# AdaLN attention and expert block: the first half-key scores ahead of the second half's splits, query work moved forward

## The chip, the cores and the metric

One Trainium2 chip, eight cores. Every core runs the same program on its own rows of the input, with no exchange between cores. The metric is the device time of one execution in microseconds, that of the slowest core.

## What is computed

One block on x of 1 x 1024 x 256, cut to what matters here:

```python
mod = (silu(c) @ wmod).reshape(1, 6, 1, -1)        # sa, ca, ga, sb, cb, gb
h = layernorm(x) * (1 + ca) + sa
q, k, v = split(h @ Wqkv + bqkv, [256, 320])       # 16 query heads, 4 key groups, 16 wide
prob = softmax(einsum('bqhd,bkhd->bhqk', q, k) / 16)
x = x + ga * (einsum('bhqk,bkhd->bqhd', prob, v) @ Wout + bout)
h = layernorm(x) * (1 + cb) + sb
x = x + gb * moe(h)                                # 8 experts of 256, top 2 by a router
```

The gates ga and gb are first kept at least 0.25 from zero. The second layer norm's shift sb and scale 1 + cb are `shift_b` and `scale_b` in the kernel.

## The kernel before

Each core owns 128 query tokens (tile 0 of a rotated x) and makes keys and values for all 1024 tokens, that is 8 tiles of 128. The tiles are worked in two halves of four. For a half, TensorE transposes the normalised rows (`transpose_half`), VectorE and ScalarE apply the modulation to one 128-row block each (`modulate`), and TensorE projects keys and values (`project_half`). The query projection, for tile 0 alone, stands between `transpose_half(1)` and `project_half(1)`.

Scores need more precision than one rounded operand has. So keys and queries are split into a rounded high part and the remainder: ScalarE writes the high parts (`key_high`, `query_high`), VectorE subtracts to get the low parts (`key_low`, and for the queries a loop at line 654, which the change makes a function `query_low`), and TensorE transposes the packed blocks (`key_rows`, `query_rows_for_max`). ScalarE, and for one block VectorE (line 659), then copies the transposes out of PSUM (`query_operand`, `key_operand`).

Scores are made twice. The first time, with tokens in the partitions, `half_scores(n, half)` gives 512 scores of head n, and VectorE's `half_max` (line 668) takes their maximum. Three PSUM banks rotate here. After the maxima of both halves of heads 0 and 1, `split_shift` (lines 702 to 707) writes them into the packed queries and `shift_rows` transposes these again; the second time (`unit_scores`, line 956) the scores come out already shifted, and ScalarE takes the exponential (line 475). The table `BETWEEN` says which other work TensorE puts between two such steps; `mod_b_scales` (step `scale`) is the first of it. It multiplies out the columns of `w_mod_b` for `scale_b`; those for `shift_b` are made ahead of the first scores (line 827 both times).

Each engine runs its own list in the written order and waits on semaphores; an instruction that waits holds everything behind it on its engine. GpSimd does memsets, the power for the layer norm, and the preparation of the expert biases (lines 336 to 347; the last is a subtraction on 8 partitions). SyncE issues the loads. Of those of the expert weights the second waits for `xT_full` of both halves, the third for `q_full` and `kv_full`, the fourth for `kx_full`.

Of the kernel before, what the change touches and what calls it, by code (L numbers as in the profile page):

```python
# [16 lines left out]
P = 128  # L17
# [61 lines left out]
def adaln_block(nc, first, x, wmod_a, wmod_b, wqkv, rows, wout, rwt, bgu, bdown, wgu, wdown, out):  # L79

    with ExitStack() as ctx:
# [38 lines left out]
        def w_down(e):  # L120
# [89 lines left out]
        tanh_c, silu_step, silu_ready, mod_a_full, mod_a_ready, mod_b_full, mod_b_ready = map(  # L210
            sem, ("tanh_c", "silu_step", "silu_ready", "mod_a_full", "mod_a_ready", "mod_b_full", "mod_b_ready"))
# [99 lines left out]
        def _(pool):  # L311
            nc.gpsimd.memset(minus_half[:, :], -0.5).then_inc(half_ready, 1)
            nc.gpsimd.memset(b_gu_raw[:, :], 0.0).then_inc(bgu_zero, 1)
# [15 lines left out]
            for tp in range(PAIRS):  # L329
                inverse_deviation(tp, slice(2 * tp, 2 * tp + 2))  # L330
                if tp == PAIRS - 1:
                    nc.gpsimd.memset(qx[:, :, :, :].bitcast(F32), 0.0).then_inc(q_zero, 1)
# [68 lines left out]
        def _(act):  # L401
# [48 lines left out]
            modulate(1)  # L450
            act.wait_ge(q_zero, 1)
            act.wait_ge(qf_ready, 1)
            for g in range(G):
                query_high(g)
            key_high(1)
            query_operand(0)
            key_operand(0, 1)
# [103 lines left out]
        def _(dve):  # L561
# [81 lines left out]
            dve.wait_ge(rows_in, 16)  # L643
            dve.wait_ge(v_ones, 2)
            key_values(0)
            value_blocks(0)
            modulate(1)
            dve.wait_ge(q_full, 1)
            nc.vector.tensor_tensor(q_f[:, :], ps[:, 6, 0:D], rows_all[:, 0:D], ALU.add).then_inc(qf_ready, 1)
            key_low(0)  # L650
            for g in range(G):
# [5 lines left out]
            key_values(1)  # L657
            dve.wait_ge(kx_full, 1)
            nc.vector.tensor_copy(k_op[:, 0, 0:BLK], ps[:, 0, :]).then_inc(k_ready_dve, 1)
            key_low(1)  # L660
            value_blocks(1)
            dve.wait_ge(mod_b_full, 1)
            nc.vector.tensor_copy(shift_b[:, :], ps[:, 2, 0:C]).then_inc(mod_b_ready, 1)
# [45 lines left out]
            for n in range(HALF_FIRST):  # L709
                half_max(n, 0)  # L710
            for n in range(H):
# [7 lines left out]
                if n == HPG - 1:  # L719
                    dve.wait_ge(misc_full, misc_count(("scale",)))  # L720
                    nc.vector.tensor_scalar(scale_b[:, :], ps[:, 7, 0:C], 1.0, None, ALU.add).then_inc(misc_free, 1)
# [20 lines left out]
            dve.wait_ge(mod_b_ready, 1)  # L742
            dve.wait_ge(xT_full, HALVES + 1)
# [450 lines left out]
```

## Time and profile before

| | us |
|---|---|
| median of 3 runs (99.03 to 99.17) | 99.05 |
| the profiled execution | 98.94 |
| its slowest core's span (core 2; the others 94.3 to 96.7) | 97.2 |
| TensorE busy | 82.9 |
| VectorE busy | 62.9 |
| ScalarE busy | 48.6 |
| GpSimd busy | 42.8 |

The span is from the first to the last instruction of the slowest core; the execution's own time lies 1.7 us above it. Busy is the sum of an engine's instructions, and says nothing of whether another engine waited for them.

### The profile page before, as it was taken

How to read it: one execution, taken by the hardware profiler on the slowest of the kernel's cores; microseconds unless marked ns; L12 is line 12 of the kernel's file. 1: busy time of each engine (PE TensorE's matmuls, PEld its weight loads, DVE VectorE, ACT ScalarE, POOL GpSimd, SP SyncE). 2: the span in 40 equal slices, each digit the busy share in tenths (PEclk: the TensorE clock that was granted, in tenths of full speed). 3: DMA queues.
4: the chain of work that ended last, by engine and by line, in shares of the span. 5: the costliest groups of instructions: out<-in, count | busy, mean ns of one | idle time of the engine just before them, and what ended most of it. 6: DMA issues, size and time to landing. Idle time of an engine off the chain costs nothing.

```text
span 97.2 us, 1621 instructions; the slowest of 8 cores (94.3 to 97.2 us)
## 1 busy us (share of the span) xinstructions
PE 82.9 (85%) x525; PEld 63.4 (65%) x525; DVE 62.9 (65%) x170; ACT 48.6 (50%) x108; POOL 42.8 (44%) x46
## 2 busy tenths in 40 slices
PE   0670399999997999999999999994999999999970
PEld 0660499797985988555644546462898878688850
DVE  0243635799989889879998374787469494446221
ACT  5000401545467889989676989620132643328310
POOL 7320320699200478999999869596200000000000
PEclk9999999999999999999999999999999999999999
DMA  2699999964997800697000000000000000000001
GB/s 51 110 79 240 376 200 296 350 258 118 354 320 199 331 3 3 236 341 293 0 0 0 0 7 0 0 3 0 0 7 0 0 0 0 3 0 0 0 0 54
DMA packets 2648, 10.28 MB, mean 106 GB/s; under 512 B 440, under 2 KB 704, under 8 KB 1744
## 3 DMA queue, kind: packets, MB, share of 16 engines
q1 hardware_dynamic: 2640, 10.18, 34.0%
q8 instruction: 4, 0.07, 0.3%
q14 instruction: 4, 0.03, 0.1%
HBM read 10.05 MB, written 0.13 MB: 105 GB/s over the span
## 4 chain that ended last, share of the span: by engine, by line
PE 67%; DVE 11%; DMA 9%; ACT 7%; issue 2%; SPq 1%; DVEq 0%
PE ps L956 9%; DMA w_mod_a<-in_wmod_a 9%; PE ps L971 9%; PE ps L1119 7%; PE ps L924 5%; PE ps L827 4%; PE ps L1096 4%; PE ps L1097 4%; PE ps L1101 4%; PE ps L867 3%; PE ps L857 3%; DVE neg_half L668 3%; PE ps L833 2%; PE ps L981 2%; ACT probs L475 2%; DVE qx L654 2%
## 5 line engine op out<-in xcount | busy, mean ns | idle before, releaser
L668 DVE TENSOR_REDUCE neg_half<-ps 128x1 f32<-128x512 f32 x32 | 20.4, 684 | 2.4 <-PE ps L924 2.2
L475 ACT ACTIVATE probs<-ps 128x512 f32<-128x512 f32 (+1 forms) x40 | 19.2, 521 | 3.4 <-PE ps L956 3.0
L956 PE MATMUL ps<-queries,keys 128*128 128x512 f32 (+1 forms) x40 | 15.3, 417 | 0.2 <-ACT probs L475 0.2
L368 POOL TENSOR_TENSOR queries<-early,gu_high 128x512 fp32r<-128x512 f32 x8 | 10.8, 1372 | 2.4 <-DVE gu_high L692 2.4
L924 PE MATMUL ps<-keys,queries 128*128 128x512 f32 x32 | 11.5, 421 | 0.3 <-ACT queries L438 0.3
L833 PE MATMUL ps<-first_sb 128*128 128x128 f32 x48 | 8.4, 333 | 3.3 <-DMA first_sb<-in_first 3.3
L956 PEld LDWEIGHTS ps<-queries,keys 128*128 128x128 f32 x40 | 7.3, 188 | 6.0 <-issue 2.5
L325 POOL TENSOR_TENSOR rstd<-var_eps,minus_half 128x2 f32<-128x2 f32 (+1 forms) x5 | 3.7, 735 | 14.9 <-DVE var_eps L571 14.9
L833 PEld LDWEIGHTS ps<-first_sb 128*128 128x128 f32 x48 | 7.8, 244 | 3.4 <-DMA first_sb<-in_first 3.3
L971 PE MATMUL ps<-probs,v_op 128*32 128x256 f32 x128 | 9.6, 389 | 0.0
L368 POOL TENSOR_TENSOR gu_low_own<-gu_first,gu_high 128x512 fp32r<-128x512 f32 x4 | 5.1, 1283 | 9.0 <-ACT gu_high L489 9.0
L827 PE MATMUL ps<-silu_rep,w_mod_a 128*128 128x1 f32 x16 | 3.5, 351 | 4.5 <-DMA w_mod_a<-in_wmod_a 4.5
L539 ACT COPY probs<-ps 128x256 f32<-128x256 f32 x8 | 3.0, 372 | 7.8 <-PE ps L1110 7.7
L793 DVE SCALAR_TENSOR_TENSOR probs<-probs,ps 128x256 f32<-128x256 f32 x8 | 3.3, 417 | 5.4 <-ACT probs L532 5.4
L827 PEld LDWEIGHTS ps<-silu_rep,w_mod_a 128*128 128x128 f32 x16 | 3.5, 330 | 4.8 <-issue 4.8
L411 ACT ACTIVATE early<-x_sb,minus_mean,rstd 128x256 f32<-128x256 f32 x4 | 2.4, 599 | 8.2 <-DVE minus_mean L588 8.2
L924 PEld LDWEIGHTS ps<-keys,queries 128*128 128x128 f32 x32 | 5.8, 188 | 1.0 <-issue 0.5
L1096 PE MATMUL ps<-gu_high,keys 128*128 128x512 f32 x16 | 6.4, 401 | 0.0
L692 DVE CAST gu_high<-early 128x512 fp32r<-128x512 f32 x8 | 5.5, 736 | 0.0
L564 DVE BATCH_NORM_STATS2 stats<-x_sb 128x6 f32<-128x256 f32 x8 | 3.0, 417 | 3.8 <-DMA x_sb<-in_x 3.8
L971 PEld LDWEIGHTS ps<-probs,v_op 128*32 128x32 f32 x128 | 2.8, 108 | 4.0 <-ACT probs L475 2.1
L867 PEld LDWEIGHTS ps<-w_qkv,early 128*128 128x128 f32 x32 | 4.5, 224 | 1.1 <-ACT early L418 0.6
(141 smaller groups left out, 175.3 us busy)
## 6 DMA issues: line engine op xcount, KB each, us to landing
early<-in_wgu SPq DMA_DIRECT2D x3, 1024.0 KB, 5.8
x_sb<-in_x SPq DMA_DIRECT2D x4, 256.0 KB, 8.1
w_mod_b<-in_wmod_b SPq DMA_DIRECT2D x1, 1024.0 KB, 11.1
gu_first<-in_wgu SPq DMA_DIRECT2D x1, 1024.0 KB, 13.1
w_mod_b<-in_wdown SPq DMA_DIRECT2D x1, 1024.0 KB, 5.9
gu_first<-in_wdown SPq DMA_DIRECT2D x1, 1024.0 KB, 7.3
w_mod_a<-in_wmod_a SPq DMA_DIRECT2D x1, 512.0 KB, 9.0
w_qkv<-in_wqkv SPq DMA_DIRECT2D x1, 384.0 KB, 8.0
```

The lines of the kernel that those rows point to most:

```text
L368: nc.gpsimd.tensor_tensor(gu_low[e][:, c, :], w_gu[e // 2][:, e % 2, c, :], gu_high[:, e, c, :].bitcast(F32), ALU.subtract).then_inc(gu_lo, 1)
L475: nc.scalar.activation(probs[:, quad % PROB_BUFS, kt % 4, cols], ps[:, MAX_BANKS + n % SCORE_BANKS, cols], ACT.Exp, scale=1.0 / HD).then_i ...
L668: nc.vector.tensor_reduce(neg_half[:, n, half:half + 1], ps[:, at % MAX_BANKS, :], AXIS_X, ALU.max, negate=True).then_inc(max_done, 1)
L692: nc.vector.tensor_copy(gu_high[:, e, c, :], w_gu[e // 2][:, e % 2, c, :]).then_inc(gu_hi_dve, 1)
L827: last = nc.tensor.matmul(col, w[:, c, at:at + P], silu_rep[:, c, 0:1], start=(c == 0), stop=(c == C - 1))
L833: nc.tensor.matmul(ps[:, bank, 0:P], ident, ident, start=True, stop=True)
L867: last = nc.tensor.matmul(ps[:, 4 + half, at:at + 2 * KV], hT[:, c, t * P:(t + 1) * P], w_qkv[:, c, D:QKV], start=(c == 0), stop=(c == C - 1))
L924: nc.tensor.matmul(ps[:, at % MAX_BANKS, :], q_max[:, g, i, :], k_op[:, g // 2, half * BLK:(half + 1) * BLK], start=True, stop=True).then_ ...
L956: nc.tensor.matmul(ps[:, MAX_BANKS + n % SCORE_BANKS, cols], k_op[:, u // 2, kt * P:(kt + 1) * P], q_exp[:, u, heads, :].rearrange("p i t ...
L971: last = nc.tensor.matmul(ps[j * VW:(j + 1) * VW, 6, cols], v_op[:, 4 * part + j, u, :], probs[:, quad % PROB_BUFS, j, cols], start=(part ...
L1096: nc.tensor.matmul(ps[:, bank, :], h2_high[:, c, :], gu_high[:, e, c, :], start=False, stop=False)
L1119: last = nc.tensor.matmul(ps[:, 0, 0:D], actT[:, e % 2, c, :], w_down(e)[:, c, :], start=False, stop=(e == EXPERTS - 1 and c == IC - 1))
```

## The change

The first three scores over the first half of the keys stand ahead of the second half's key transposes, splits and value blocks, and `project_half(1)` stands behind the first query and key transposes. The query projection stands ahead of `transpose_half(1)`. ScalarE and VectorE treat the first of four query groups early and the other three later. The memset of the packed queries stands second in GpSimd's list. The columns of `shift_b` are no longer made ahead of the scores: `mod_b_scales` makes both.

```diff
@@ -310,6 +310,7 @@
         @block.gpsimd
         def _(pool):
             nc.gpsimd.memset(minus_half[:, :], -0.5).then_inc(half_ready, 1)
+            nc.gpsimd.memset(qx[:, :, :, :].bitcast(F32), 0.0).then_inc(q_zero, 1)
             nc.gpsimd.memset(b_gu_raw[:, :], 0.0).then_inc(bgu_zero, 1)
             nc.gpsimd.memset(b_gu[:, :].bitcast(F32), 0.0).then_inc(bgu_zero, 1)
             nc.gpsimd.memset(kx[:, :, :, 2, :].bitcast(F32), 0.0).then_inc(k_ones, 1)
@@ -328,8 +329,6 @@
             pool.wait_ge(half_ready, 1)
             for tp in range(PAIRS):
                 inverse_deviation(tp, slice(2 * tp, 2 * tp + 2))
-                if tp == PAIRS - 1:
-                    nc.gpsimd.memset(qx[:, :, :, :].bitcast(F32), 0.0).then_inc(q_zero, 1)
 
 
             pool.wait_ge(bgu_in, 2 * 16)
@@ -447,14 +446,15 @@
             normalise(2)
             normalise(3)
             key_high(0)
-            modulate(1)
             act.wait_ge(q_zero, 1)
             act.wait_ge(qf_ready, 1)
-            for g in range(G):
+            query_high(0)
+            modulate(1)
+            query_operand(0)
+            key_operand(0, 1)
+            for g in range(1, G):
                 query_high(g)
             key_high(1)
-            query_operand(0)
-            key_operand(0, 1)
             for slot in range(SLOTS):
                 key_operand(1, slot)
             for g in range(1, G):
@@ -640,27 +640,12 @@
                                         kx[:, tiles, :, 0, :].bitcast(F32), ALU.subtract).then_inc(k_lo, 1)
 
 
-            dve.wait_ge(rows_in, 16)
-            dve.wait_ge(v_ones, 2)
-            key_values(0)
-            value_blocks(0)
-            modulate(1)
-            dve.wait_ge(q_full, 1)
-            nc.vector.tensor_tensor(q_f[:, :], ps[:, 6, 0:D], rows_all[:, 0:D], ALU.add).then_inc(qf_ready, 1)
-            key_low(0)
-            for g in range(G):
+            def query_low(g):
                 at = rows_of(g)
                 dve.wait_ge(q_hi, g + 1)
                 nc.vector.tensor_tensor(qx[:, g, :, at + 3 * HD:at + 4 * HD],
                                         q_f[:, :].rearrange("p (i g d) -> p g i d", g=G, d=HD)[:, g, :, :],
                                         qx[:, g, :, at:at + HD].bitcast(F32), ALU.subtract).then_inc(q_lo, 1)
-            key_values(1)
-            dve.wait_ge(kx_full, 1)
-            nc.vector.tensor_copy(k_op[:, 0, 0:BLK], ps[:, 0, :]).then_inc(k_ready_dve, 1)
-            key_low(1)
-            value_blocks(1)
-            dve.wait_ge(mod_b_full, 1)
-            nc.vector.tensor_copy(shift_b[:, :], ps[:, 2, 0:C]).then_inc(mod_b_ready, 1)
 
             def half_max(n, half):
                 at = max_step(n, half)
@@ -706,8 +691,25 @@
                 dve.wait_ge(max_joined, 2 * step)
                 nc.vector.tensor_reduce(lo.bitcast(F32), max_parts[:, n, :], AXIS_X, ALU.add).then_inc(shift_lo, 1)
 
-            for n in range(HALF_FIRST):
-                half_max(n, 0)
+            dve.wait_ge(rows_in, 16)
+            dve.wait_ge(v_ones, 2)
+            key_values(0)
+            dve.wait_ge(q_full, 1)
+            nc.vector.tensor_tensor(q_f[:, :], ps[:, 6, 0:D], rows_all[:, 0:D], ALU.add).then_inc(qf_ready, 1)
+            key_low(0)
+            query_low(0)
+            modulate(1)
+            value_blocks(0)
+            dve.wait_ge(kx_full, 1)
+            nc.vector.tensor_copy(k_op[:, 0, 0:BLK], ps[:, 0, :]).then_inc(k_ready_dve, 1)
+            for g in range(1, G):
+                query_low(g)
+            key_values(1)
+            half_max(0, 0)
+            key_low(1)
+            half_max(1, 0)
+            value_blocks(1)
+            half_max(2, 0)
             for n in range(H):
                 if n >= HALF_FIRST:
                     half_max(n, 0)
@@ -718,7 +720,8 @@
                     split_shift(n // HPG + 2, n // HPG, 1)
                 if n == HPG - 1:
                     dve.wait_ge(misc_full, misc_count(("scale",)))
-                    nc.vector.tensor_scalar(scale_b[:, :], ps[:, 7, 0:C], 1.0, None, ALU.add).then_inc(misc_free, 1)
+                    nc.vector.tensor_copy(shift_b[:, :], ps[:, 7, 0:C]).then_inc(mod_b_ready, 1)
+                    nc.vector.tensor_scalar(scale_b[:, :], ps[:, 7, C:2 * C], 1.0, None, ALU.add).then_inc(misc_free, 1)
                 if n == 3 * HPG + 1:
                     normalise_heads(0)
             for i in HIGH_AT_DVE[0]:
@@ -740,6 +743,7 @@
             dve.wait_ge(x1_ready, 1)
             normalise(KT, x1[:, :], x1n[:, :])
             dve.wait_ge(mod_b_ready, 1)
+            dve.wait_ge(misc_free, misc_count(("scale",)))
             dve.wait_ge(xT_full, HALVES + 1)
             nc.vector.tensor_scalar(h2T[:, 1, :], ps[:, 2, 0:P], scale_b[:, 1:2], shift_b[:, 1:2], ALU.mult,
                                     ALU.add).then_inc(h2_dve, 1)
@@ -843,7 +847,7 @@
             def mod_b_column(bank, i):
 
                 pe.wait_ge(mod_b_in, 16)
-                return columns(ps[:, bank, i % C:i % C + 1], w_mod_b, D + i * P)
+                return columns(ps[:, bank, i:i + 1], w_mod_b, D + i * P)
 
             def transpose_half(half):
 
@@ -886,11 +890,10 @@
             keep_warm(5, 2)
             pe.wait_ge(wqkv_in, 16)
             project_half(0)
-            transpose_half(1)
             for c in range(C):
                 last = nc.tensor.matmul(ps[:, 6, 0:D], hT[:, c, 0:P], w_qkv[:, c, 0:D], start=(c == 0), stop=(c == C - 1))
             last.then_inc(q_full, 1)
-            project_half(1)
+            transpose_half(1)
 
             def query_rows_for_max(g):
                 pe.wait_ge(q_hi, g + 1)
@@ -902,10 +905,7 @@
             pe.wait_ge(mod_a_ready, 2)
             query_rows_for_max(0)
             key_rows(0, 1)
-
-            for c in range(C):
-                last = mod_b_column(2, c)
-            last.then_inc(mod_b_full, 1)
+            project_half(1)
 
             def half_scores(n, half):
 
@@ -918,9 +918,6 @@
                 pe.wait_ge(q_ready, g + 1)
                 if at >= MAX_BANKS:
                     pe.wait_ge(max_done, at - MAX_BANKS + 1)
-                if at == 2:
-
-                    pe.wait_ge(mod_b_ready, 1)
                 nc.tensor.matmul(ps[:, at % MAX_BANKS, :], q_max[:, g, i, :], k_op[:, g // 2, half * BLK:(half + 1) * BLK],
                                  start=True, stop=True).then_inc(max_full, 1)
 
@@ -1001,25 +998,25 @@
 
             def mod_b_scales():
                 misc_free_before(("scale",))
-                for c in range(C):
-                    last = mod_b_column(7, C + c)
+                for c in range(2 * C):
+                    last = mod_b_column(7, c)
                 last.then_inc(misc_full, 1)
 
             def gate_chunk(b, c):
 
                 pe.wait_ge(q_ready, G)
+                pe.wait_ge(mod_b_in, 16)
                 at = (0, 3 * D)[b]
                 nc.tensor.matmul(ps[:, 6, b * D:(b + 1) * D], silu_rep[:, c, :], w_mod_b[:, c, at:at + D],
                                  start=(c == 0), stop=(c == C - 1)).then_inc(gates_full, 1)
 
 
-            half_scores(0, 0)
+            for n in range(HALF_FIRST):
+                half_scores(n, 0)
 
             pe.wait_ge(v_ready, 1)
             key_rows(1, 0)
-            half_scores(1, 0)
             key_rows(1, 1)
-            half_scores(2, 0)
 
             pe.wait_ge(v_ready, 2)
             query_rows_for_max(1)
```

VectorE, from behind the bias of the first half's keys. L625 is `key_values`, L631 `value_blocks`, L595 `modulate(1)`, L639 `key_low`, L668 `half_max`, L702 the first instruction of `split_shift`. Before:

```order
L631 TENSOR_TENSOR v_op<-ps,rows_all 128x16x16
L595 TENSOR_SCALAR early<-ps,scale_a,shift_a 128x512 [waits xT_full,mod_a_ready]
L649 TENSOR_TENSOR q_f<-ps,rows_all 128x256 [waits q_full]
L639 TENSOR_TENSOR early<-k_f,early 128x16x16 [waits k_hi]
L654 TENSOR_TENSOR qx<-q_f,qx 128x4x16 [waits q_hi] x4
L625 TENSOR_TENSOR k_f<-ps,rows_all 128x256 [waits kv_full]
L659 CAST keys<-ps 128x512 [waits kx_full]
L639 TENSOR_TENSOR early<-k_f,early 128x16x16 [waits k_hi]
L631 TENSOR_TENSOR v_op<-ps,rows_all 128x16x16
L663 COPY shift_b<-ps 128x2 [waits mod_b_full]
L668 TENSOR_REDUCE neg_half<-ps 128x1 [waits max_full] x5
L702 TENSOR_REDUCE max_parts<-neg_half 128x2 [waits qx_full,max_done]
```

and now, with L646 as `query_low` and L653 as `half_max` (three more of these and `split_shift` follow):

```order
L698 TENSOR_TENSOR q_f<-ps,rows_all 128x256 [waits q_full]
L639 TENSOR_TENSOR early<-k_f,early 128x16x16 [waits k_hi]
L646 TENSOR_TENSOR qx<-q_f,qx 128x4x16 [waits q_hi]
L595 TENSOR_SCALAR early<-ps,scale_a,shift_a 128x512 [waits xT_full,mod_a_ready]
L631 TENSOR_TENSOR v_op<-ps,rows_all 128x16x16
L704 CAST keys<-ps 128x512 [waits kx_full]
L646 TENSOR_TENSOR qx<-q_f,qx 128x4x16 [waits q_hi] x3
L625 TENSOR_TENSOR k_f<-ps,rows_all 128x256 [waits kv_full]
L653 TENSOR_REDUCE neg_half<-ps 128x1 [waits max_full]
L639 TENSOR_TENSOR early<-k_f,early 128x16x16 [waits k_hi]
L653 TENSOR_REDUCE neg_half<-ps 128x1 [waits max_full]
L631 TENSOR_TENSOR v_op<-ps,rows_all 128x16x16
```

`q_f` and the first `query_low` moved ahead of `modulate(1)`, and the first maxima moved between the key splits and value blocks of the second half.

TensorE, from the first half's projection to the first scores. L867 is `project_half`, L857 a transpose of normalised rows, L891 the query projection, L877 `key_rows`, L882 `query_rows_for_max`, L924 a score, L827 a column. Before:

```order
L867 MATMUL ps<-w_qkv,early 128x128 x8
L857 MATMUL ps<-first_sb,early 128x128 x8
L891 MATMUL ps<-w_qkv,early 128x256 x2
L867 MATMUL ps<-w_qkv,early 128x128 x8
L877 MATMUL ps<-first_sb,early 128x128 x4
L882 MATMUL ps<-first_sb,qx 128x128 x4
L877 MATMUL ps<-first_sb,early 128x128 x4
L827 MATMUL ps<-silu_rep,w_mod_b 128x1 x4
L924 MATMUL ps<-keys,queries 128x512
L877 MATMUL ps<-first_sb,early 128x128 x4
L924 MATMUL ps<-keys,queries 128x512
```

and now, with L871 as `project_half`, L894 as the query projection, L861 as the row transpose, L881 and L886 as the packed transposes and L921 as a score:

```order
L871 MATMUL ps<-w_qkv,early 128x128 x8
L894 MATMUL ps<-w_qkv,early 128x256 x2
L861 MATMUL ps<-first_sb,early 128x128 x8
L881 MATMUL ps<-first_sb,early 128x128 x4
L886 MATMUL ps<-first_sb,qx 128x128 x4
L881 MATMUL ps<-first_sb,early 128x128 x4
L871 MATMUL ps<-w_qkv,early 128x128 x8
L921 MATMUL ps<-keys,queries 128x512 x3
L881 MATMUL ps<-first_sb,early 128x128 x8
L886 MATMUL ps<-first_sb,qx 128x128 x4
L921 MATMUL ps<-keys,queries 128x512
```

The projection of the second half moved behind the first packed transposes, and three scores moved together behind it; the columns are gone from here.

TensorE again, around the other place of columns. L943 and L940 are `shift_rows`, L1012 and L1010 a gate chunk, L956 and L953 the scores for the exponentials. Before:

```order
L943 MATMUL ps<-first_sb,qx 128x128 x2
L924 MATMUL ps<-keys,queries 128x512 x2
L1012 MATMUL ps<-w_mod_b,silu_rep 128x256
L956 MATMUL ps<-queries,keys 128x256 x2
L827 MATMUL ps<-silu_rep,w_mod_b 128x1 x4
L956 MATMUL ps<-queries,keys 128x256
L924 MATMUL ps<-keys,queries 128x512 x2
```

and now:

```order
L940 MATMUL ps<-first_sb,qx 128x128 x2
L921 MATMUL ps<-keys,queries 128x512 x2
L1010 MATMUL ps<-w_mod_b,silu_rep 128x256
L953 MATMUL ps<-queries,keys 128x256 x2
L831 MATMUL ps<-silu_rep,w_mod_b 128x1 x8
L953 MATMUL ps<-queries,keys 128x256
L921 MATMUL ps<-keys,queries 128x512 x2
```

The four columns' matmuls that left the first place have joined the four here; in the trace each is recorded as two.

## Rows read from the trace of the kernel before

**Rows 1.** Busy time by engine and granted clock (PEclk) in two stretches of core 2.

```profile
core 2: us, PE busy (x) PEld busy (x) DVE busy (x) ACT busy (x) POOL busy (x), PEclk, DMA share, GB/s
21.00:27.00 6.00, 5.52 (x45) 5.04 (x43) 5.74 (x13) 3.60 (x9) 3.86 (x5) 1.00 0.65 223
27.00:31.00 4.00, 3.77 (x26) 2.98 (x25) 3.60 (x9) 2.95 (x6) 0.00 (x0) 1.00 0.86 270
```

**Rows 2.** Timeline of VectorE: start, us, engine, line, [idle before it, releaser].

```profile
18.88 1.78 DVE L575 TENSOR_SCALAR early<-x_sb,mean_var,rstd 128x256 f32<-128x256 f32 x1
20.58 0.40 DVE L625 TENSOR_TENSOR k_f<-ps,rows_all 128x256 f32<-128x256 f32 x1
...
21.49 0.81 DVE L595 TENSOR_SCALAR early<-ps,scale_a,shift_a 128x512 f32<-128x512 f32 x1 [0.17 <-PE ps L857]
22.28 0.42 DVE L649 TENSOR_TENSOR q_f<-ps,rows_all 128x256 f32<-128x256 f32 x1
22.62 0.58 DVE L639 TENSOR_TENSOR early<-k_f,early 128x256 fp32r<-128x256 f32 x1
23.12 2.10 DVE L654 TENSOR_TENSOR qx<-q_f,qx 128x64 fp32r<-128x64 f32 x4
25.15 0.41 DVE L625 TENSOR_TENSOR k_f<-ps,rows_all 128x256 f32<-128x256 f32 x1
25.49 0.67 DVE L659 CAST keys<-ps 128x512 fp32r<-128x512 f32 x1
26.25 0.42 DVE L639 TENSOR_TENSOR early<-k_f,early 128x256 fp32r<-128x256 f32 x1
...
27.35 3.48 DVE L668 TENSOR_REDUCE neg_half<-ps 128x1 f32<-128x512 f32 x5 [0.28 <-PE ps L924]
```

**Rows 3.** Line 654: shortest, median and longest in ns.

```profile
L654 DVE TENSOR_TENSOR qx<-q_f,qx x4: 210/417/1285, 23.1 to 25.0; 128x64 fp32r<-128x64 f32 x4
```

**Rows 4.** Timeline of GpSimd.

```profile
6.74 0.71 POOL L325 TENSOR_TENSOR rstd<-var_eps,minus_half 128x2 f32<-128x2 f32 x1 [3.44 <-DVE var_eps L571]
...
18.71 1.80 POOL L332 MEMSET qx<- 128x2048 f32 x1
...
23.75 1.26 POOL L347 TENSOR_TENSOR b_gu<-b_gu_raw,w_mod_a 8x512 fp32r<-8x512 f32 x1
```

**Rows 5.** Timeline of TensorE.

```profile
11.20 3.54 PE L827 MATMUL ps<-silu_rep,w_mod_a 128*128 128x1 f32 x16 [4.55 <-DMA w_mod_a<-in_wmod_a]
...
17.62 2.79 PE L867 MATMUL ps<-w_qkv,early 128*128 128x128 f32 x16 [0.22 <-DVE early L595]
20.25 1.12 PE L857 MATMUL ps<-first_sb,early 128*128 128x128 f32 x8
21.21 1.03 PE L891 MATMUL ps<-w_qkv,early 128*128 128x256 f32 x4
22.44 2.02 PE L867 MATMUL ps<-w_qkv,early 128*128 128x128 f32 x16 [0.20 <-ACT early L418]
...
24.74 0.60 PE L882 MATMUL ps<-first_sb,qx 128*128 128x128 f32 x4
...
25.62 0.95 PE L827 MATMUL ps<-silu_rep,w_mod_b 128*128 128x1 f32 x8
26.84 0.47 PE L924 MATMUL ps<-keys,queries 128*128 128x512 f32 x1 [0.28 <-ACT queries L438]
```

**Rows 6.** Timeline of ScalarE.

```profile
22.79 0.90 ACT L432 CAST qx<-q_f 128x128 fp32r<-128x128 f32 x4 [0.47 <-DVE q_f L649]
25.60 0.62 ACT L425 CAST early<-k_f 128x512 fp32r<-128x512 f32 x1 [1.91 <-DVE k_f L625]
```

**Rows 7.** The chain that ended last: start, us, what.

```profile
30.86 0.16 DVE max_parts L702
...
33.02 0.79 PE ps L827 x8
...
35.20 0.38 ACT probs L475
```

More of the change, by code:

```diff
@@ L208, in adaln_block @@
             sem, ("q_zero", "k_ones", "v_ones", "half_ready", "bgu_zero", "pick_ready"))
-        tanh_c, silu_step, silu_ready, mod_a_full, mod_a_ready, mod_b_full, mod_b_ready = map(
-            sem, ("tanh_c", "silu_step", "silu_ready", "mod_a_full", "mod_a_ready", "mod_b_full", "mod_b_ready"))
+        tanh_c, silu_step, silu_ready, mod_a_full, mod_a_ready, mod_b_ready = map(
+            sem, ("tanh_c", "silu_step", "silu_ready", "mod_a_full", "mod_a_ready", "mod_b_ready"))
         gates_full, gates_evac, gate_step, gates_ready, wout_gated, x_biased_ready = map(
```

## The prediction

> **What bounds the kernel now.** I first read the span and clock of each core, then the chain that ended last, then each engine's timeline between 17 and 36 us, where all the moved instructions lie. Core 2 is the slowest, and the rows are its own. From 20.58 to 30.86 us the work hangs on VectorE: it is busy 5.74 of 6.00 us in one window and 3.60 of 4.00 us in the next [rows 1]. It adds the key bias (`key_values(0)`, 20.58), modulates, makes `q_f`, splits keys and queries, reduces five half rows to a maximum, and starts the first `split_shift` at 30.86 [rows 2, 7]; TensorE's first `shift_rows` waits for that. From 33.02 on the chain is TensorE, piece behind piece, until ScalarE's exponential at 35.20 [rows 7]. TensorE's granted clock is 1.00, its level of 2.4 GHz, throughout [rows 1]. So two sums decide: when `split_shift` starts, and what TensorE has to do just before 33.81 us. Two places are not the bound: eight column matmuls at 25.62 (0.95 us) end at 26.57, before TensorE's wait for `queries` ends at 26.84; and the `qx` memset of 1.80 us at 18.71 on GpSimd [rows 4, 5].
>
> One row matters more than its size. Of VectorE's four query subtractions (L654, `query_low`) the shortest took 210 ns and the longest 1285 [rows 3]. The long one lies inside GpSimd's 1.26 us subtraction L347, from 23.75 to 25.01 [rows 4]. The layer-norm step at 18.88 took 1.78 us, to just behind the end of the memset that began at 18.71; that cost nothing, since the projection that `key_values(0)` waits for ends only at 17.62 + 2.79 = 20.41 [rows 2, 4, 5]. GpSimd work thus holds up VectorE instructions that take their data from SBUF alone.
>
> **The memset moved.** It now stands before four other memsets on GpSimd, whose next work is at 6.74 after 3.44 us idle [rows 4]: 1.80 us fit there. SyncE meets its wait for `bgu_zero` behind seven earlier loads, VectorE its wait for `v_ones` at 20.58 [rows 2]. VectorE's small `silu_rep` writes may stall behind those memsets by under 2 us; TensorE wants them only at 11.20, when `w_mod_a` has landed [rows 5]. Price 0. But everything behind the old place moves up by the memset's 1.80 us, so L347 now runs from 23.75 - 1.80 = 21.95 to 23.21 [rows 4]. Before, it hit the third query subtraction. What does it hit now?
>
> **The new order, worked forward from 20.58.** `q_f`: its four matmuls start at 20.25 in place of the transposes and take 1.03, so 21.28; VectorE follows 0.17 later, as `key_values` does on 20.41, at 21.45 [rows 2, 5]. The gap that `value_blocks(0)` filled stays empty. `key_low(0)` at 21.79 (an instruction of this size frees the engine after 0.34: 22.28 to 22.62), done about 22.15. `query_low(0)` needs ScalarE's copy: `q_f` to first subtraction is 22.28 to 23.12 = 0.84, so 22.29 [rows 2]. That is inside GpSimd's 21.95 to 23.21. I take it as held until 23.21 plus a tail of about 0.1: done 23.3. If GpSimd instead has to wait for `key_low(0)`, it is 23.5. Nothing else may pass it: `modulate(1)` stands behind it on VectorE. That is the loss: the same 1.07 us (1.285 - 0.210) as before, but at a place where TensorE and ScalarE wait too.
>
> `modulate(1)` starts about 23.33, 0.81 to 24.14 [rows 2]. TensorE has done `key_rows(0,0)`, and gets `q_lo` at 23.45; four transposes step 0.44 (24.74 to 25.62 is two groups), so `query_rows` to 23.99, `key_rows(0,1)` to 24.43, and only then `project_half(1)`, whose sixteen matmuls take 2.02: 26.45 [rows 5]. Scores of heads 0 to 2 follow; the first is complete at 26.29 + 0.47 = 26.76. ScalarE meanwhile evacuates the queries (24.19) and keys (24.68) at 0.5 each, and starts `query_high(1)` at 25.2; the copy steps 0.23 (0.90 for four), so the three late `query_low` end at 26.15, just in time for `key_values(1)` at 26.45 + 0.17 = 26.62 [rows 2, 5, 6]. `value_blocks(0)` and the 0.67 us key copy fit between [rows 2].
>
> Then VectorE: maximum (0,0) 26.96 to 27.65 (3.48 for five is 0.70 each); `key_low(1)` needs ScalarE's `key_high(1)`, 25.15 to 26.25 = 1.10 behind `key_values`, so 27.72; maximum (1,0) 28.06; `value_blocks(1)` 28.75; maximum (2,0) 29.09 to 29.78 [rows 2]. TensorE cannot go on before `k_lo`: 27.72 + 0.42 + 0.13 = 28.27. Two groups to 29.15, and then it waits for `value_blocks(1)` (`v_ready`), which now stands behind a maximum: 29.29. Four transposes, 0.39, then score (0,1) from 29.68 to 30.15. VectorE waits 0.41 and starts its maximum at 30.19; (1,1) at 30.89; **`split_shift` at 31.59 against 30.86: +0.73 us.** Without the collision every time from 22.5 on is 0.9 earlier: 30.70, -0.16. These are the bounds of this term, and I take the upper, since on all eight cores the order of the two engines is the same.
>
> What is moved beside this is hidden: `q_ready` (the last query transposes follow score (1,1) and end about 31.2, their cast 0.6 later, and the first user stands behind the shift rows and both of head 3's scores); the w_gu loads, released up to 1.9 us later by `kv_full` (24.46 before, 26.45 now), whose first reader stands behind most of the first sixteen exponentials; `shift_b`, now 0.15 us in the idle time before head 4's maxima; the wait for `mod_b_ready` at the third score, which had been met.
>
> **Columns.** The eight column matmuls that were hidden now stand with the other eight in `mod_b_scales`, between two `unit_scores`. The chain prices eight there at 0.79 [rows 7], and every piece until 35.20 waits behind them: **+0.79**. ScalarE has idle time there but its exponentials need those scores; from 35.20 it is ScalarE that is full, then TensorE. Nothing downstream waits for something fixed, so both terms reach the end. From below the price is 0, if ScalarE or VectorE proves the bound at 33.8.
>
> **Sum:** 0.73 + 0.79 = +1.5 us. The profiled execution took 98.94, so 100.4; against the median of 99.05 it is 100.55, and I say 100.5.
>
> **A rule.** The collision stands on its rows [rows 3, 4]. The Trainium skill's page "SBUF — State Buffer", section "Who interferes with whom", says that a VectorE instruction with two SBUF inputs contends with a GpSimd instruction that reads SBUF, and that whichever issues first keeps the port for its whole length. By that rule this subtraction (L346 in the changed code) can also be the one that waits, behind `key_low(0)`, and `query_low(0)` ends at 23.5: 100.7 instead of 100.5. The trace of before agrees in the case where GpSimd is first.
>
> **Rivals.**
> *Faster: VectorE is the whole story.* In the old order it paid 1.07 us to the collision and had short waits. If the new order keeps it fed (the early scores waiting in PSUM, the collision missed), from 21.45 it needs: `q_f`, two `key_low`, `key_values(1)`, two `value_blocks` at 0.34; `modulate` 0.81; copy 0.67; four subtractions 0.21; five maxima 0.70: 7.9 us, `split_shift` at 29.3, -1.5. With the columns +0.79 that is 98.3. For it: rows 1. Against: `v_ready` and `k_lo` now stand between maxima, and TensorE waits for both. It decides if `query_low(0)` takes under 0.3 us and no maximum waits for TensorE.
> *One term falls away.* Collision missed: -0.16 + 0.79 = 99.7. Columns hidden: +0.73 = 99.8. Both: 98.9, no change.
> *TensorE falls to a slower pace.* Sixteen projection matmuls took 2.79 us at 17.62, after idle time, and 2.02 at 22.44 [rows 5]. The new order leaves TensorE idle for 0.8 us near 23 and 1.2 us near 27.5. If its 5 us of work from there ran at the first pace, it adds 5 x 0.4, half of it covered by VectorE: about 101.5 to 102.
> That the change does nothing is excluded by the order of instructions.
>
> **Chances.** Forecast 0.52 (its own range 99.9 to 101.1); one term away 0.27; slow pace 0.05; faster 0.12; both terms away or otherwise no change 0.04. About 0.2% is what a measurement tells apart. Faster 0.12, same 0.04, slower 0.84. The range leaves out the faster rival and the slow pace: 99.3 to 101.1.
>
> **What would show it.** The longest of the `query_low` instructions is the first and not the third, over 0.8 us; VectorE's `modulate(1)` starts about 2.8 us behind `key_values(0)` (0.9 before); VectorE idles before the fourth maximum; `split_shift` starts 11.0 us behind `key_values(0)` where it was 10.3; the columns are sixteen in one piece of 1.6 us in the chain. A `query_low(0)` of 0.2 us, or a chain without the columns, would make me wrong.

## The result, and the profile after

| | before | after |
|---|---|---|
| median, us | 99.11 | 102.44 |
| ratio to before | | 1.0336 (95% interval 1.0277 to 1.0396) |
| the profiled execution, us | 98.94 | 102.33 |
| slowest core's span, us | 97.2 (core 2) | 100.5 (core 5) |

The kernel became 3.4% slower: more than twice the 1.5 us that the prediction gave, and outside its range of 99.3 to 101.1. Some executions of any kernel on all eight cores are slower by some per cent, with a lower granted clock on some cores (111.14 us in one of the four of the changed kernel): the ratios here and below leave them out, the medians take them in.

One number tells the cores apart: S, from the start of the first half's projection to the start of the first `split_shift`. Before, S lies between 13.15 and 13.40 us on all eight cores. After, it is 14.20 to 14.24 on cores 0 to 2 and 15.86 to 15.88 on cores 3 to 7. Core 5 is the slowest. Its VectorE, to be read against [rows 2]:

```profile
18.62 1.81 DVE L588 SCALAR_TENSOR_TENSOR minus_mean<-mean_var,rstd 128x2 f32<-128x2 f32 x1 [0.58 <-POOL rstd L326]
20.36 0.77 DVE L575 TENSOR_SCALAR early<-x_sb,mean_var,rstd 128x256 f32<-128x256 f32 x1
21.04 0.41 DVE L625 TENSOR_TENSOR k_f<-ps,rows_all 128x256 f32<-128x256 f32 x1
21.38 0.41 DVE L698 TENSOR_TENSOR q_f<-ps,rows_all 128x256 f32<-128x256 f32 x1
22.14 1.12 DVE L639 TENSOR_TENSOR early<-k_f,early 128x256 fp32r<-128x256 f32 x1 [0.35 <-ACT early L424]
23.18 0.21 DVE L646 TENSOR_TENSOR qx<-q_f,qx 128x64 fp32r<-128x64 f32 x1
23.32 0.80 DVE L595 TENSOR_SCALAR early<-ps,scale_a,shift_a 128x512 f32<-128x512 f32 x1
...
26.25 0.62 DVE L646 TENSOR_TENSOR qx<-q_f,qx 128x64 fp32r<-128x64 f32 x3 [1.20 <-ACT qx L431]
28.37 0.42 DVE L625 TENSOR_TENSOR k_f<-ps,rows_all 128x256 f32<-128x256 f32 x1 [1.50 <-PE ps L871]
28.71 0.68 DVE L653 TENSOR_REDUCE neg_half<-ps 128x1 f32<-128x512 f32 x1
...
31.92 1.36 DVE L653 TENSOR_REDUCE neg_half<-ps 128x1 f32<-128x512 f32 x2 [0.48 <-PE ps L921]
33.31 0.16 DVE L687 TENSOR_REDUCE max_parts<-neg_half 128x2 f32<-128x4 f32 x1
```

L588 and L575 are the last layer-norm steps. L588 writes two numbers per partition and takes 1.81 us here. Before, it took 0.16 on all eight cores, though GpSimd's memset (18.71 to 20.51 on core 2) was running [rows 4]:

```profile
18.80 0.16 DVE L588 SCALAR_TENSOR_TENSOR minus_mean<-mean_var,rstd 128x2 f32<-128x2 f32 x1 [0.58 <-POOL rstd L325]
```

L575 takes 0.77, less than the 1.78 for which the memset held it before [rows 2], but it comes behind the longer L588. So the key bias (L625) starts 3.59 us behind the projection's start (17.45), where it was 20.58 - 17.62 = 2.96 [rows 2, 5]. `key_low(0)` (L639) takes 1.12 in place of 0.41 to 0.72; the first `query_low` (L646) takes 0.21. GpSimd beside it, as in [rows 4]:

```profile
18.57 0.85 POOL L335 TENSOR_SCALAR b_gu_raw<-b_gu_raw 40x256 f32<-40x256 f32 x1
19.39 1.03 POOL L338 CAST pick<-first_sb 128x1024 fp32r<-128x1024 f32 x1
20.37 0.60 POOL L342 CAST w_mod_a<-b_gu_raw 40x512 fp32r<-40x512 f32 x1
21.04 0.61 POOL L345 CAST b_gu<-w_mod_a 32x512 fp32r<-32x512 f32 x1
21.73 1.25 POOL L346 TENSOR_TENSOR b_gu<-b_gu_raw,w_mod_a 8x512 fp32r<-8x512 f32 x1
```

L588 starts inside L335 and ends with L338, the next GpSimd instruction; L575 lies over L342; L639 starts inside the long subtraction L346 and ends 0.28 behind it. These VectorE steps, which take all their data from SBUF, are held until GpSimd's instruction is over. The key bias L625, which reads PSUM, takes its usual 0.41 beside GpSimd's L345. TensorE, against [rows 5]:

```profile
17.45 2.02 PE L871 MATMUL ps<-w_qkv,early 128*128 128x128 f32 x16 [0.22 <-DVE early L595]
...
21.18 0.66 PE L861 MATMUL ps<-first_sb,early 128*128 128x128 f32 x4 [0.40 <-DVE early L575]
23.41 0.63 PE L881 MATMUL ps<-first_sb,early 128*128 128x128 f32 x4 [1.57 <-DVE early L639]
...
25.19 3.14 PE L871 MATMUL ps<-w_qkv,early 128*128 128x128 f32 x16
28.09 0.95 PE L921 MATMUL ps<-keys,queries 128*128 128x512 f32 x3
30.05 1.07 PE L881 MATMUL ps<-first_sb,early 128*128 128x128 f32 x8 [1.01 <-DVE early L639]
...
33.87 0.41 PE L940 MATMUL ps<-first_sb,qx 128*128 128x128 f32 x2 [0.66 <-DVE qx L692]
```

It waits 0.40 us in the row transposes and 1.57 us before the first key transposes. Then the second half's projection takes 3.14 us for sixteen matmuls, where it took 2.02. The windows say why:

```profile
core 5: us, PE busy (x) PEld busy (x) DVE busy (x) ACT busy (x) POOL busy (x), PEclk, DMA share, GB/s
23.00:25.00 2.00, 1.59 (x12) 1.62 (x13) 2.00 (x5) 0.42 (x1) 0.00 (x0) 0.82 0.44 123
25.00:28.00 3.00, 3.00 (x17) 3.00 (x16) 0.67 (x4) 1.34 (x5) 0.00 (x0) 0.55 0.69 273
```

The granted clock (PEclk) is 0.55 on the mean from 25 to 28 us; in the steps of 2 us it is 0.50 from 25 to 27, the level of 1.2 GHz. Before, it was 1.00 here [rows 1]. On cores 0 to 2 it stays 1.00 after the change too, and the projection takes 1.95. Core 0:

```profile
17.66 3.14 PE L871 MATMUL ps<-w_qkv,early 128*128 128x128 f32 x16 [0.22 <-DVE early L595]
...
23.64 0.63 PE L881 MATMUL ps<-first_sb,early 128*128 128x128 f32 x4 [1.08 <-DVE early L639]
...
24.98 1.95 PE L871 MATMUL ps<-w_qkv,early 128*128 128x128 f32 x16
```

The two groups of cores differ in the first projection. On cores 3 to 7 it takes 2.02 to 2.05 us; TensorE is done early, and then idles 0.37 to 0.40 us and 1.57 us. On cores 0 to 2 it takes 2.83 to 3.27, and only one wait is left, of 0.57 to 1.38 us.

The chain around `mod_b_scales`, against [rows 7] (start, us, what):

```profile
33.31 0.16 DVE max_parts L687
...
35.51 1.68 PE ps L831 x16
...
38.58 0.39 ACT probs L475
```

The sixteen column records are one piece of 1.68 us (eight took 0.79 before).

On core 5 this adds up: S is 15.86 - 13.24 = 2.62 longer than on core 2 before, the columns 0.89, and its projection starts 0.17 sooner: 3.34, against 100.5 - 97.2 = 3.3 us of span. What remains is to show where the 2.62 come from.

### The profile page after: what moved, and what is told of

Its sections match the earlier page's. It is cut to its first block, busy times and chain, and to the rows that moved or that the text cites. A ratio compares the mean times of both kernels' runs of the same rounds, so it can differ in the third digit from the quotient of the medians.

```text
span 100.5 us, 1624 instructions; the slowest of 8 cores (97.8 to 100.5 us)
## 1 busy us (share of the span) xinstructions
PE 83.9 (83%) x525; PEld 64.2 (64%) x525; DVE 63.8 (64%) x170; ACT 48.5 (48%) x108; POOL 42.8 (43%) x46
## 4 chain that ended last, share of the span: by engine, by line
PE 67%; DVE 10%; DMA 9%; ACT 7%; issue 2%; SPq 1%; POOL 1%; DVEq 0%
PE ps L953 9%; DMA w_mod_a<-in_wmod_a 9%; PE ps L968 9%; PE ps L1116 7%; PE ps L831 5%; PE ps L921 4%; PE ps L1093 4%; PE ps L1098 4%; PE ps L1094 4%; PE ps L871 3%; PE ps L881 3%; PE ps L837 2%; PE ps L978 2%; ACT probs L475 2%; PE ps L1062 2%
## 5 line engine op out<-in xcount | busy, mean ns | idle before, releaser
L653 DVE TENSOR_REDUCE neg_half<-ps 128x1 f32<-128x512 f32 x32 | 20.4, 683 | 2.5 <-PE ps L921 2.2
L953 PE MATMUL ps<-queries,keys 128*128 128x512 f32 (+1 forms) x40 | 15.3, 418 | 0.2 <-ACT probs L475 0.2
L953 PEld LDWEIGHTS ps<-queries,keys 128*128 128x128 f32 x40 | 7.3, 188 | 6.0 <-issue 2.5
L921 PE MATMUL ps<-keys,queries 128*128 128x512 f32 x32 | 11.0, 417 | 0.0
L921 PEld LDWEIGHTS ps<-keys,queries 128*128 128x128 f32 x32 | 5.7, 189 | 0.8 <-issue 0.2
L871 PE MATMUL ps<-w_qkv,early 128*128 128x128 f32 x32 | 5.2, 328 | 0.2 <-DVE early L595 0.2
L871 PEld LDWEIGHTS ps<-w_qkv,early 128*128 128x128 f32 x32 | 5.0, 246 | 0.5 <-issue 0.5
```

The lines of the kernel that those rows point to most:

```text
L653: nc.vector.tensor_reduce(neg_half[:, n, half:half + 1], ps[:, at % MAX_BANKS, :], AXIS_X, ALU.max, negate=True).then_inc(max_done, 1)
L871: last = nc.tensor.matmul(ps[:, 4 + half, at:at + 2 * KV], hT[:, c, t * P:(t + 1) * P], w_qkv[:, c, D:QKV], start=(c == 0), stop=(c == C - 1))
L921: nc.tensor.matmul(ps[:, at % MAX_BANKS, :], q_max[:, g, i, :], k_op[:, g // 2, half * BLK:(half + 1) * BLK], start=True, stop=True).then_ ...
L953: nc.tensor.matmul(ps[:, MAX_BANKS + n % SCORE_BANKS, cols], k_op[:, u // 2, kt * P:(kt + 1) * P], q_exp[:, u, heads, :].rearrange("p i t ...
```

## The experiments

The theory after reading the two traces: the memset's new place lets GpSimd's bias work run beside VectorE's SBUF steps, these are held, TensorE idles for it, and on five cores its clock then falls. The rivals: the new order alone does this, or the clock falls for another reason than the idle time. Each run's summary, with S on its eight cores:

| run | median us | ratio to before, interval | S, us |
|---|---|---|---|
| changed kernel | 102.44 | 1.0336 (1.0277 to 1.0396) | 14.2 (3 cores), 15.9 (5) |
| `after_keep_warm` | 101.36 | 1.0235 (1.0181 to 1.0289) | 14.22 to 14.41 |
| `after_memset_back` | 100.53 | 1.0143 (1.0101 to 1.0186) | 13.54 to 13.56 |
| `after_bias_late` | 100.03 | 1.0064 (1.0026 to 1.0102) | 12.57 to 13.43 |
| `after_bias_late_columns_idle` | 99.08 | 0.9979 (0.9952 to 1.0006) | 12.11 to 13.51 |
| `before_columns_moved` | 99.92 | 1.0072 (1.0047 to 1.0098) | 13.13 to 13.40 |
| `before_memset_moved` | 99.29 | 1.0023 (0.9996 to 1.0050) | 13.36 to 13.47 |
| `before_bias_late` | 98.95 | 0.9967 (0.9944 to 0.9989) | 12.72 to 13.13 |
| `before_memset_early_bias_late` | 98.83 | 0.9967 (0.9944 to 0.9990) | 12.01 to 13.35 |
| `before_warm_start` | 97.42 | 0.9893 (0.9857 to 0.9929) | 13.14 to 13.20 |
| `best_warm_start` | 96.53 | 0.9796 (0.9746 to 0.9845) | 11.89 to 11.91 |

Ratios are to the kernel before on the same chip. Its own median was 99.16 beside `after_keep_warm`, `after_bias_late`, `before_memset_moved` and `before_columns_moved`, 98.67 beside the two warm starts, and 99.12 beside the other four.

### Filling TensorE's idle time in the changed kernel

```diff
             transpose_half(1)
...
+            keep_warm(5, 5)
             key_rows(0, 0)
```

> The changed kernel with five extra identity products on TensorE, written to a PSUM bank not in use, between the transposes of the second half and the first key transposes (where TensorE idled 1.1 to 1.6 us). Measure: S, from the start of the first half's projection to the start of the first split_shift, per core (13.2 to 13.4 us before; after the change 14.2 on the cores whose granted clock stays 1.00, and 15.9 on those where it falls to 0.50 at the second half's projection). Theory: the idle time makes the clock fall. Then no core falls, the second projection's sixteen matmuls take about 2.0 us on all of them and not 3.1, S is 14.2 to 14.3 everywhere and the time is 102.4 - 1.6 = 100.8 us. Rival: the clock falls for another reason (load on the die), then some cores still have S near 15.9 and the time stays at 102.4.

S is 14.22 to 14.41 on every core, and no second projection took longer than 1.95. Core 5's two projections:

```profile
16.67 2.39 PE L871 MATMUL ps<-w_qkv,early 128*128 128x128 f32 x16 [0.22 <-DVE early L595]
...
23.97 1.95 PE L871 MATMUL ps<-w_qkv,early 128*128 128x128 f32 x16
```

With TensorE at work in the same stretch the clock fell on no core, with all of VectorE's holds still there, and each of the four executions (101.05 to 101.70) was faster than any of the changed kernel (102.31 at best). This speaks for the idle time. As a comparison of cores it is not complete: the five that fell had a first projection of 2.02 to 2.05 us, and here it took 2.39 to 3.48, so that even without the products some of them would have idled less. `after_memset_back` and `after_bias_late_columns_idle`, below, have such cores.

In the changed kernel the fall costs 15.87 - 14.23 = 1.64 us of S. The time fell by 1.1 us in the medians, less than the expected 1.6; the interval of the ratio (1.8 to 2.9% over before) just allows 1.8, which is S and the columns.

### Taking GpSimd's bias work out of the stretch

```diff
+            pool.wait_ge(k_lo, 2)
             pool.wait_ge(bgu_in, 2 * 16)
             nc.gpsimd.tensor_scalar(b_gu_raw[:, INNER:2 * INNER], ...
```

> The changed kernel with GpSimd's preparation of the expert biases (six instructions, 5.2 us) waiting for the second half's key_low. Theory: their moving up into VectorE's SBUF work is what holds VectorE (L588 1.80 us, L575 0.77, L639 1.12). Then these take 0.16, 0.41 and 0.42, TensorE's gap before the key transposes shrinks to under 0.4 us, no core's clock falls, S is 13.1 to 13.3, and what is left is the columns: 99.05 + 0.9 = 99.9 us. Rival: the new order itself leaves TensorE idle and the clock falls without any hold: S still 15 or more on some cores, time over 101.5.

No VectorE step is held any more. Core 1:

```profile
18.39 0.16 DVE L589 SCALAR_TENSOR_TENSOR minus_mean<-mean_var,rstd 128x2 f32<-128x2 f32 x1 [0.58 <-POOL rstd L326]
18.47 0.41 DVE L576 TENSOR_SCALAR early<-x_sb,mean_var,rstd 128x256 f32<-128x256 f32 x1
19.95 0.42 DVE L626 TENSOR_TENSOR k_f<-ps,rows_all 128x256 f32<-128x256 f32 x1 [1.07 <-PE ps L872]
...
21.06 0.43 DVE L640 TENSOR_TENSOR early<-k_f,early 128x256 fp32r<-128x256 f32 x1
21.56 0.23 DVE L647 TENSOR_TENSOR qx<-q_f,qx 128x64 fp32r<-128x64 f32 x1
```

(The lines stand one further down.) The clock fell on no core at the second projection (1.95 us everywhere), and the time is 100.03, where 99.9 was expected: 2.4 of the 3.3 us are gone. S spread from 12.57 to 13.43, wider than expected at both ends: nothing now hides how long the first projection takes, which is 2.48 to 3.33 us as a core's clock rises sooner or later. From the key bias to `split_shift` it is 9.95 on every core.

### The memset put back

```diff
-            nc.gpsimd.memset(qx[:, :, :, :].bitcast(F32), 0.0).then_inc(q_zero, 1)
...
                 inverse_deviation(tp, slice(2 * tp, 2 * tp + 2))
+                if tp == PAIRS - 1:
+                    nc.gpsimd.memset(qx[:, :, :, :].bitcast(F32), 0.0).then_inc(q_zero, 1)
```

> The changed kernel with only the memset put back behind the layer norm's powers. Theory: L588 and L575 are as before (0.16, 1.78 to the memset's end) and the key bias starts 2.96 to 3.3 behind the projection's start, but the biases' first instructions now meet key_low(0) and query_low(0), which are held 0.4 to 0.7 us together; TensorE idles about 0.9 us in place of 1.57, S is 13.6 to 14.0 and the clock stays on all or most cores: 100.6 us. Rival: the clock falls as in the changed kernel and the time is 102.

S is 13.54, with `key_low(0)` at 0.45 to 0.97 and `query_low(0)` at 0.51 to 0.63; TensorE waits up to 1.40 us for them, and its clock falls on no core, not even on core 3, whose first projection takes 2.02 us. The time is as expected, S a little under the expected 13.6. The moved memset thus cost 102.44 - 100.53 = 1.9 us of the 3.3.

### The memset alone, in the kernel before

```diff
+            nc.gpsimd.memset(qx[:, :, :, :].bitcast(F32), 0.0).then_inc(q_zero, 1)
             nc.gpsimd.memset(b_gu_raw[:, :], 0.0).then_inc(bgu_zero, 1)
...
-                if tp == PAIRS - 1:
-                    nc.gpsimd.memset(qx[:, :, :, :].bitcast(F32), 0.0).then_inc(q_zero, 1)
```

> The kernel before with only the memset of the packed queries moved to the start of GpSimd's list. Theory: the biases' work now starts on GpSimd as the layer norm's last VectorE steps begin, so L588 takes 1.8 us and L575 0.77, and the key bias starts 0.6 us later; but the long subtraction on GpSimd then lies beside VectorE's modulate, which reads PSUM, and the four query subtractions lose their hold of 1.07 us. Net -0.4 us on S (12.8), 98.6 us. Rival, the prediction's own price of 0 for the moved memset's start: the hold only goes away, -1.07, 98.0 us. A third: the hold at the start leaves TensorE idle and its clock falls, S 14.5 or more, 100.5 us.

A miss: 98.6 was expected, and there is no gain. The key bias starts at 3.60 (3.72 on core 1), as expected, and the four query subtractions take 0.82 together in place of 1.7 to 2.1. But what they save is not there to be had. VectorE, core 5:

```profile
24.07 0.82 DVE L653 TENSOR_TENSOR qx<-q_f,qx 128x64 fp32r<-128x64 f32 x4
25.45 0.42 DVE L624 TENSOR_TENSOR k_f<-ps,rows_all 128x256 f32<-128x256 f32 x1 [0.56 <-PE ps L866]
```

Now it waits 0.56 us for the second half's projection (L866). Before, the held subtraction filled part of this wait. The theory had subtracted 1.27 us of work from a stretch of which TensorE set the end.

### The columns alone, in the kernel before

```diff
-            for c in range(C):
-                last = mod_b_column(2, c)
-            last.then_inc(mod_b_full, 1)
...
-                for c in range(C):
-                    last = mod_b_column(7, C + c)
+                for c in range(2 * C):
+                    last = mod_b_column(7, c)
```

> The kernel before with only the columns of shift_b moved from before the first scores to the step where those of scale_b are made. Theory: the eight matmuls cost their full length there, the sixteen take 1.7 us in the chain where eight took 0.8, and S is unchanged at 13.2 to 13.4: 99.05 + 0.85 = 99.9 us. Rival: ScalarE or VectorE is the bound there and the time stays at 99.1.

S is unchanged and the time is 0.7% longer (0.47 to 0.98%), as expected. Core 0's columns are one row of double length:

```profile
32.51 1.84 PE L827 MATMUL ps<-silu_rep,w_mod_b 128*128 128x1 f32 x16
```

### The biases late in the kernel before, without and with the early memset

The edits are those above.

> The kernel before with only GpSimd's preparation of the expert biases waiting for the second half's key_low. Theory after the first four runs: of the 1.07 us for which one query subtraction is held, VectorE would have waited about 0.5 anyway for the second half's projection, so the key bias of the second half starts 0.5 us sooner: S (start of the first projection to start of split_shift) 12.7 to 12.9 where it is 13.15 to 13.4, 98.6 us. Rival, as the prediction had it: all of 1.07, S 12.2, 98.1 us.

> The kernel before with the memset at the start of GpSimd's list and the biases' preparation behind the second half's key_low: nothing on GpSimd beside the stretch. Theory: no VectorE instruction is held; the key bias follows the projection's end by 0.17, at 2.6 to 3.4 us behind its start, with the core's clock; S is that plus 9.7, so 12.3 to 13.1, and the time 98.5 us, no slower than with the biases alone moved. Rival: the hold that goes was hidden and the time is that of the run with only the biases moved.

The first: S is 12.72 to 12.75 on six cores, 0.5 less than before, as expected; the time fell by 0.33% (0.11 to 0.56%), where 0.5 was expected. The rest of the key bias's start, 2.96, is the memset's hold of L575. The second: with that gone too, the key bias starts between 2.25 and 3.60, with the core's clock, and `split_shift` 9.74 to 9.76 behind it. The expected 98.5 did not come; the ratio is the same as of the first, as the rival had it. The slowest core of the profiled execution is one with a late rise of the clock (first projection 3.19 us): there the key bias starts at 3.33, later than the hold had allowed it.

### The new order without holds and without the columns' price

```diff
             for n in range(HALF_FIRST):
                 half_scores(n, 0)
+            pe.wait_ge(qf_ready, 1)
+            for c in range(C):
+                last = mod_b_column(6, c)
+            last.then_inc(mod_b_full, 1)
```

> The changed kernel with the biases' preparation late and the columns of shift_b in TensorE's idle time behind the three scores, in a free bank. It is the new order without holds and without the columns' price. Theory: the order itself neither gains nor loses: S as in the changed kernel with late biases (12.6 to 13.4), the chain's columns 0.8 and not 1.7, and 100.03 - 0.8 = 99.2 us. If the new order has a gain of its own, it is 98.5 or less, below the old order with the same GpSimd edits.

99.08, where 99.2 was expected. From the key bias to `split_shift` the new order takes 9.95 on every core, the old one with the same GpSimd edits 9.75. So the order gains nothing of its own; it costs 0.2 of this stretch (the medians differ by 0.25, the intervals overlap). On core 5 the first projection takes 2.02 us, as on the cores that fell in the changed kernel; here TensorE has no wait over 0.25 us before the second, and that takes 1.95. The new order without idle time does not bring the fall.

### Warm starts

```diff
             pe.wait_ge(first_in, 16)
-            keep_warm(5, 7)
+            keep_warm(5, 24)
```

> The kernel before with 24 identity products in place of 7 at TensorE's start, so that it works through most of the wait for w_mod_a. The keep_warm run showed that products in idle time hold the clock. Theory: on every core the sixteen column products take 1.8 us and not 3.5, and the first projection 2.0 us and not up to 3.4, so modulate of the first half starts up to 2.5 us sooner, if the layer norm's inputs are there: about 2 us off the time, 97 us. Rival: the clock still falls or the DMA is the bound, then 99.1.

> The same with the memset at GpSimd's start and the biases' preparation behind the second half's key_low. Theory: with a fast first projection the layer norm's step of 1.78 us that the memset holds would be the bound (key bias 2.96 behind the projection's start), and here it is not (2.2), so this one is 0.7 to 1.2 us below the run with the products alone: 96 us. Rival: no difference, as the two GpSimd edits together gave no more than the biases alone at the old pace.

The `keep_warm` run pointed here: before, TensorE idles 4.55 us for `w_mod_a` and then takes 3.54 us for sixteen column records [rows 5]. Core 3 of the second run:

```profile
2.99 8.04 PE L833 MATMUL ps<-first_sb 128*128 128x128 f32 x48 [2.99 <-DMA first_sb<-in_first]
10.86 1.84 PE L827 MATMUL ps<-silu_rep,w_mod_a 128*128 128x1 f32 x16
...
14.90 2.02 PE L867 MATMUL ps<-w_qkv,early 128*128 128x128 f32 x16 [0.81 <-DVE early L595]
```

The columns take 1.84 to 1.92 us and the projection 2.02, on all eight cores of this run. In the first run the wait is then for VectorE's held L575, as was expected of it (core 3):

```profile
17.85 0.66 PE L857 MATMUL ps<-first_sb,early 128*128 128x128 f32 x4 [0.63 <-DVE early L575]
```

and S is 13.14 to 13.20 against 11.89 to 11.91. On two cores of the first run the clock did not hold: it fell to 0.50 from 13.0 us on (core 2) and from 14.1 us on (core 7), and the first projection took 2.65 and 2.96. TensorE had idled 0.55 and 0.72 us, then worked through the columns without a wait and was in the row transposes. So a fall can come behind less idle time than the 1.57 us of the changed kernel.

The first run gains 98.67 - 97.42 = 1.25 us in the medians, and 1.1% (0.7 to 1.4%) by the ratio, where about 2 us were expected. The slowest core's span fell by the full 2.2 us, to 95.0, but the profiled execution lies 2.7 us above it in place of 1.7; why stays open. The second run is 2.0% faster than the kernel before (1.6 to 2.5%), the best of the study, with executions from 95.01 to 100.91. It gains 2.1 us where some 3 were expected, and lies 0.9 below the first, as expected.

## Why the prediction was wrong

- **What bounds the kernel: partly right.** VectorE and then TensorE set the chain. But the 1.07 us by which L347 held a query subtraction were priced as if all were on the path. With it gone S fell by 0.5 only (`before_bias_late`); the rest hid behind the second projection.
- **The memset, "Price 0": wrong.** Its own length was free at the start, as said, but the prediction followed only L347 among the instructions behind it. The others met the layer norm's last steps: L588 took 1.81 in place of 0.16, and the key bias started 0.63 later. "GpSimd work thus holds up VectorE instructions that take their data from SBUF alone" was also too wide: L588 ran unheld beside the memset. Putting the memset back took 1.9 us off, most of it by way of the clock (last but one point).
- **The collision with `query_low(0)`: right in place and size, on another instruction.** On seven cores the one held is `key_low(0)`, 1.12 us, as it starts after L346; on core 1 it is `query_low(0)`, 1.20. The order of the two engines was thus not the same on all eight cores, which the prediction had given as its reason for taking the upper bound. The rule of the Trainium skill ("SBUF — State Buffer", "Who interferes with whom": whichever issues first keeps the port) agrees with these two pairs, in which GpSimd was first. It had been used for the one pair, and not for L588, which reads two SBUF operands as well. For L588 the trace differs from the rule: it began inside L335, and by the rule its turn would have come at that one's end, 19.42. It was held through L338 too, which began only after it.
- **`split_shift` +0.73: mis-sized for the cores whose clock stayed.** They show 14.22 - 13.24 = +0.98, as the key bias came later and the held instruction was another.
- **The columns, +0.79: right.** +0.89 in the chain, +0.7% in time alone.
- **The failed step is TensorE's slower pace, which stood at nothing in the sum.** It was a rival with 0.05, and "half of it covered by VectorE". It came on five of eight cores, the slowest among them, and cost 1.64 us of S with no cover, since VectorE itself waits 1.50 us for that projection. With +0.98 and +0.89, less the 0.17 by which core 5's first projection starts sooner, it makes the 3.34 us. The prediction saw the gap near 23 us as 0.8 us; it was 1.57, behind another of 0.40. Both gaps come from the holds behind the memset's price of 0. That idle time brings the fall is borne out by the runs without it; which idle time does, and which not, stays open.
- The faster rival did not come: even without any hold the new order is not better fed. Of the signs named, the first was wrong as written (on seven cores the longest `query_low` was not the first), `modulate(1)` started 2.3 us behind the key bias on core 5 and not 2.8, `split_shift` 11.0 us behind the key bias was 10.6 to 10.8 on the cores with a kept clock and 12.3 on core 5, and the wait before the fourth maximum and the columns were as named.

## What to carry to other kernels

When an instruction leaves an engine's list, slide everything behind it and lay each moved piece, not the longest alone, beside what the neighbour engine does at that time. When a change makes TensorE wait, price its clock as well as the wait: the cost came on the matmuls behind the gap. A hold that a trace shows is worth only what its end releases; look at what the held engine would have waited for next.

## What the runs showed of the hardware

- A GpSimd instruction can hold up even a VectorE instruction of two elements per partition: L588 took 1.81 us in place of 0.16, through the rest of a GpSimd TENSOR_SCALAR and the whole of the CAST behind it. Beside a GpSimd memset the same instruction took 0.16, while L575 behind it was held to the memset's end (1.78 in place of 0.41). VectorE's maxima (PSUM to SBUF, L653 in the changed kernel) took 0.68 us beside GpSimd's work in `after_bias_late` as well as without it.
- The clock differs from core to core in one execution. With 1.57 us of TensorE idle time, and 0.37 to 0.40 before it, all five such cores of the changed kernel fell to 0.50 ahead of the second projection. With one wait of 1.38 us (core 2 of the changed kernel), 1.40 (core 3 of `after_memset_back`) or 1.27 (core 0 of `before_memset_moved`) none did; yet two cores of `before_warm_start` fell with 0.55 and 0.72 us ahead of the small column products. What decides it was not settled.
- The profile gives 1.00 as the granted clock from 11 to 16 us of the kernel before on core 2, while the column products run at half their later pace (3.54 us for sixteen, 0.95 for eight). On core 4 of the same execution the profile gives 0.50 for this stretch, with the same 3.54 us; so the 1.00 on core 2 can't be taken at its word. The Trainium skill's page "TensorE: Matmul & The Clock Gate", section "What's actually happening", has 1.2 GHz as the state of a TensorE that has been idle. The paces of these rows, behind 4.55 us of idle time [rows 5], agree with that, and the profile's column on core 2 does not.
